# Norm statistics by one operation per tile, roots by Newton's steps on VectorE, and histogram planes in 8 wide operations

**Profiler page.** How to read it: one execution, slowest core, us unless ns; L and a number is a source line. 1 busy time by engine, 2 the same in 40 slices (tenths; PEclk the granted TensorE clock), 3 DMA queues, 4 the chain that set the end, 5 groups by cost and what they waited for, 6 DMA issues and landing times.

```text
span 768.0 us, 10609 instructions
## 1 busy us (share of the span) xinstructions
PE 592.5 (77%) x3788; PEld 383.1 (50%) x3788; DVE 515.4 (67%) x1336; ACT 253.6 (33%) x743; POOL 263.4 (34%) x253
## 2 busy tenths in 40 slices
PE   3688778699989898998731507688845699999995
PEld 2355555478778696966621403464634333333331
DVE  4766765768799999987765269592364545565554
ACT  4533321521331212154000002533354545554541
POOL 5300000418888888877775051300052000000000
PEclk9957988555788988899555557855985689999999
DMA  7000000101301111121111040000000000000000
GB/s 202 4 1 1 0 1 13 42 18 20 42 20 21 21 21 20 21 50 37 22 8 7 6 79 1 0 0 1 1 1 1 1 0 1 15 0 15 1 14 15
DMA packets 22428, 14.23 MB, mean 19 GB/s; under 512 B 12557, under 2 KB 19684, under 8 KB 22116
## 3 DMA queue, kind: packets, MB, share of 16 engines
q1 hardware_dynamic: 17764, 12.03, 6.4%
q0 software_dynamic: 4608, 1.48, 2.7%
HBM read 11.79 MB, written 1.71 MB: 18 GB/s over the span
## 4 chain that ended last, share of the span: by engine, by line
PE 42%; POOL 28%; DVE 14%; issue 9%; ACT 3%; DMA 2%; POOLq 0%; DVEq 0%
POOL gs L534 26%; PE PS L1157 8%; PE PS L1127 8%; PE PS L841 4%; PE PS L822 3%; PE PS L1136 3%; PE PS L1066 2%; PE PS L859 2%; PE PS L833 2%; PE PS L924 2%; PE PS L868 1%; PE PS L813 1%; DMA xca<-in_x_dram 1%; POOL red L517 1%; ACT sq L595 1%
## 5 line engine op out<-in xcount | busy, mean ns | idle before, releaser
L534 POOL DMA_INDIRECT gs<-table_s_dram,idx x144 | 201.7, 1401 | 45.0 <-issue 43.6
L1783 DVE TENSOR_TENSOR big<-big,PS 128x512 f32<-128x512 f32 x88 | 56.4, 684 | 52.2 <-PE PS L1136 52.2
L516 POOL TENSOR_SCALAR red<-red 128x8 f32<-128x8 f32 x20 | 6.5, 326 | 224.2 <-ACT sq L595 223.6
L965 PE MATMUL PS<-big 128*128 128x128 fp8e4 x1024 | 74.1, 247 | 12.0 <-DVE big L1543 12.0
L965 PEld LDWEIGHTS PS<-big 128*128 128x128 fp8e4 x1024 | 73.0, 114 | 14.9 <-DVE big L1543 14.9
L1127 PE MATMUL PS<-xca,keys 64*128 64x512 f32 x256 | 68.9, 658 | 5.1 <-ACT big L759 5.1
L759 ACT ACTIVATE big<-PS,cols 128x512 f32<-128x512 f32 x88 | 53.4, 688 | 57.4 <-PE PS L1127 57.4
L1543 DVE TENSOR_SCALAR big<-oute 128x256 int32<-128x256 int32 x256 | 59.2, 400 | 0.5 <-PE PS L965 0.2
L949 PE MATMUL PS<-big,msg 128*120 128x276 bf16 (+49 forms) x218 | 34.4, 320 | 30.0 <-issue 30.0
L595 ACT ACTIVATE sq<-xn 128x64 f32<-128x64 f32 x160 | 38.4, 241 | 30.4 <-DVE xn L1315 21.2
L988 PE MATMUL PS<-w,xn 128*128 128x64 f32 x256 | 47.6, 346 | 0.0
(11 more groups left out here) (301 smaller groups left out, 1068.8 us busy)
## 6 DMA issues: line engine op xcount, KB each, us to landing
hiT<-rows_dram SPq DMA_DIRECT2D x12, 256.0 KB, 3.2
gs<-table_s_dram,idx POOLq DMA_INDIRECT x144, 2.6
big<-in_L_ffn_edge_index_dram SPq DMA_DIRECT2D x1, 2048.0 KB, 12.3
big<-rows_dram SPq DMA_DIRECT2D x6, 256.0 KB, 3.4
xca<-in_x_dram SPq DMA_DIRECT2D x1, 1024.0 KB, 8.4
keys<-in_L_ffn_W_dram SPq DMA_DIRECT2D x2, 512.0 KB, 6.6
out_dram<-big SPq DMA_DIRECT2D x8, 128.0 KB, 2.5
dst_all<-in_L_ffn_W_dram SPq DMA_DIRECT2D x1, 512.0 KB, 8.8
```

The source lines that it names most:

```text
L534: nc.gpsimd.indirect_dma_start(gs[:, n % RB, j, :], None, table_s, bass.IndirectOffsetOnAxis(idx_s[:, c:c + 1], axis=0)).then_inc(sem(f"ro ...
L965: ins = mm(count_acc, codes[:, 0, q, :], codes[:, 1, q, :], start=False, stop=False, skip_group_check=True)
L1783: V.tensor_tensor(h, h, PS[:, 3 + m % 2, :], ALU.mult).then_inc(sem("h1_gated"), 1)
```

**Timings so far.**

| | before |
|---|---|
| median of 3 runs | 772.25 us |
| the profiled execution's own time | 770.03 us |
| span of its profile | 768.0 us |
| granted TensorE clock, mean | 0.781 |
| TensorE busy | 592.5 us (77%) |
| VectorE busy | 515.4 us (67%) |
| ScalarE busy | 253.6 us (33%) |
| GpSimd busy | 263.4 us (34%) |
| chain that ended last | PE 42%, POOL 28%, DVE 14%, issue 9%, ACT 3%, DMA 2% |

**Computes.**

```python
x = x + conv0(ln_c(x))                 # linear attention, 8 heads
t = to_tokens(x)
t = t + ffn0(ln_t(t), edges)           # GAT over 262144 edges gives gates of 4 experts
x = from_tokens(t)
x = x + conv1(ln_c(x))                 # rmsnorm, linear attention 4 heads, rmsnorm of its output
t = to_tokens(x)
t = t + ffn1(ln_t(t))                  # 8 experts, top 2
# in the GAT: LayerNorm over 16 values of each node; edges of the last node are many
# (indices are clamped), so they are counted per source node (a histogram)
def ln(v):     return (v - mean(v)) / sqrt(var(v) + eps)
def rmsnorm(v, g): return v * rsqrt(sum(v * v) + 1e-12) * g * 64 ** 0.5
```

**Patch.** For the four layer norms (`ln0`, `ln1`, `ln2`, `ln4`) VectorE takes the statistics of each tile with one `bn_stats`, joins the even and odd halves for all 32 tiles at once, takes the inverse root of all 32 by an integer first guess and three Newton steps, and writes each normed tile with one subtract-and-multiply. The root of the norm over the GAT's sums and the rmsnorm after the second attention use the same steps; for the latter ScalarE squares 8 tiles in one operation and VectorE sums them, and VectorE scales tile by tile. GpSimd's roots and ScalarE's squares with accumulation are gone. In the histogram, the shift that makes the words covers 1024 words in one operation instead of 4 x 256, and the planes are made by 8 operations of 1024 words instead of 32 of 256. GpSimd's `pick` table is started after the sums are read, without a root ahead of it.

```diff
-            def inverse_roots(stage, scale, eps):
-
-                for q in range(NQ):
-                    pool.wait_ge(sem("ln_sq"), rounds_before(stage) + q + 1)
-                    ss, var, r = (red[:, k, QT * q:QT * (q + 1)] for k in (0, 2, 3))
-                    pool_step(nc.gpsimd.tensor_scalar(var, ss, scale, eps, ALU.mult, ALU.add))
-                    nc.gpsimd.tensor_tensor(r, var, mhalf[:, 0:QT], ALU.pow).then_inc(sem("ln_rstd"), 1)
...
-            pool.wait_ge(sem("gat_var"), 1)
-            nc.gpsimd.tensor_tensor(red[:, 3, :], red[:, 2, :], mhalf[:, :], ALU.pow).then_inc(sem("gat_rstd"), 1)
-
+            pool.wait_ge(sem("sums_made"), 1)
+            pool.wait_ge(sem("sums_read"), 1)
             nc.gpsimd.memset(pick[:, :, :], 0.0).then_inc(sem("pick_steps"), 1)
...
-            squares("ln3r")
-            squares("ln4")
+            for q in range(NQ):
+                T8 = slice(QT * q, QT * (q + 1))
+                act.wait_ge(sem("z_made"), q + 1)
+                nc.scalar.activation(sq[:, T8, :], xn[:, T8, :], ACT.Square).then_inc(sem("z_squared"), 1)
...
-                pe.wait_ge(sem("planes_made"), 32 * (c + 1))
+                pe.wait_ge(sem("planes_made"), 8 * (c + 1))
...
+            def inverse_root(v, r, h, t):
+
+
+                then(V.tensor_scalar(h, v, -0.5, None, ALU.mult))
+                then(V.tensor_scalar(r.bitcast(I32), v.bitcast(I32), -0.5, float(0x5f3759df), ALU.mult, ALU.add))
+                for _ in range(3):
+                    then(V.tensor_tensor(t, r, r, ALU.mult))
+                    then(V.tensor_tensor(t, t, h, ALU.mult))
+                    then(V.scalar_tensor_tensor(out=r, in0=t, scalar=1.5, in1=r, op0=ALU.add, op1=ALU.mult))
+
+            def layer_norm(stage, ready, scale, eps):
+
                 for q in range(NQ):
                     ready(q)
-                    sums(q, xt, stage)
+                    for t in range(QT * q, QT * (q + 1)):
+                        ins = V.bn_stats(bst[:, t, :], xt[:, t, :])
+                then(ins)
+                odd, mean, var, r, h, tmp = (red[:, k, :] for k in range(6))
+                V.tensor_tensor(mean, bst[:, :, 1], bst[:, :, 4], ALU.add)
+                V.tensor_tensor(var, bst[:, :, 2], bst[:, :, 5], ALU.add)
+                then(V.tensor_tensor(odd, bst[:, :, 1], bst[:, :, 4], ALU.subtract))
+                then(V.scalar_tensor_tensor(out=odd, in0=odd, scalar=C / 4.0, in1=odd, op0=ALU.mult, op1=ALU.mult))
+                V.tensor_scalar(mean, mean, 0.5, None, ALU.mult)
+                then(V.tensor_tensor(var, var, odd, ALU.add))
+                then(V.tensor_scalar(var, var, scale, eps, ALU.mult, ALU.add))
+                inverse_root(var, r, h, tmp)
                 for q in range(NQ):
-                    scaled(q, stage, f"{stage}_xn")
-                    if after:
-                        after(q)
+                    for t in range(QT * q, QT * (q + 1)):
+                        ins = V.tensor_scalar(xn[:, t, :], xt[:, t, :], mean[:, t:t + 1], r[:, t:t + 1], ALU.subtract,
+                                              ALU.mult)
+                    ins.then_inc(sem(f"{stage}_xn"), 1)
...
-                for k in range(4):
-                    V.tensor_tensor(words[:, k, :], ones_i[:, :].broadcast_to([P, HC]), words[:, k, :],
-                                    ALU.logical_shift_left).then_inc(sem("words_made"), 1)
...
+                flat = words[:, :, :].rearrange("p k n -> p (k n)")
+                V.tensor_tensor(flat, ones_i[:, :].broadcast_to([P, 4 * HC]), flat, ALU.logical_shift_left)\
+                    .then_inc(sem("words_made"), 1)
...
-                for d in range(2):
-                    for h in range(2):
-                        for w in range(8):
-                            V.tensor_scalar(planes[:, d, :, h, w], words[:, 2 * d + h, :], abs(6 - w), 0x40404040,
-                                            ALU.logical_shift_left if w <= 6 else ALU.logical_shift_right,
-                                            ALU.bitwise_and).then_inc(sem("planes_made"), 1)
+                for w in range(8):
+                    V.tensor_scalar(planes[:, :, :, :, w].rearrange("p d n h -> p d h n"),
+                                    words[:, :, :].rearrange("p (d h) n -> p d h n", h=2), abs(6 - w), 0x40404040,
+                                    ALU.logical_shift_left if w <= 6 else ALU.logical_shift_right,
+                                    ALU.bitwise_and).then_inc(sem("planes_made"), 1)
...
-            V.tensor_scalar(red[:, 2, :], red[:, 0, :], 1.0 / F0, LN_EPS, ALU.mult, ALU.add).then_inc(sem("gat_var"), 1)
-            dve.wait_ge(sem("gat_rstd"), 1)
+            then(V.tensor_scalar(red[:, 2, :], red[:, 0, :], 1.0 / F0, LN_EPS, ALU.mult, ALU.add))
+            inverse_root(red[:, 2, :], red[:, 3, :], red[:, 4, :], red[:, 5, :])
...
+            for q in range(NQ):
+                T8 = slice(QT * q, QT * (q + 1))
+                dve.wait_ge(sem("z_squared"), q + 1)
+                ins = V.tensor_reduce(red[:, 2, T8], sq[:, T8, :], X, ALU.add)
+            then(ins)
+            then(V.tensor_scalar(red[:, 2, :], red[:, 2, :], RMS_EPS, None, ALU.add))
+            inverse_root(red[:, 2, :], red[:, 7, :], red[:, 4, :], red[:, 5, :])
 
             def add_attention1(q):
-                scaled(q, "ln3r", "z_scaled")
-                dve.wait_ge(sem("z_scaled"), q + 1)
                 T8 = slice(QT * q, QT * (q + 1))
-                then(V.tensor_tensor(sq[:, T8, :], xn[:, T8, :], bc(go1[:, :], 1, QT), ALU.mult))
+                for t in range(QT * q, QT * (q + 1)):
+                    ins = V.scalar_tensor_tensor(out=sq[:, t, :], in0=xn[:, t, :], scalar=red[:, 7, t:t + 1], in1=go1[:, :],
+                                                 op0=ALU.mult, op1=ALU.mult)
+                then(ins)
                 then(V.tensor_tensor(xt[:, T8, :], xt[:, T8, :], sq[:, T8, :], ALU.add))
 
-            layer_norm("ln4", add_attention1)
+            layer_norm("ln4", add_attention1, 1.0 / C, LN_T_EPS)
```

More of the change, by code:

```diff
@@ L157, in metaformer @@
         blocks = sb("blocks", [P, P])
-        mhalf = sb("mhalf", [P, NT])
+        bst = sb("bst", [P, NT, 6])
         wkv0 = sb("wkv0", [P, 4, C])
@@ L306, in qe @@
             return big[:, 4096 + 512 * (u % 4):4096 + 512 * (u % 4 + 1)].rearrange("p (k d) -> p k d", d=HEAD_DIM)
-        def rounds_before(stage):
-            return NQ * ("ln0", "ln1", "ln2", "ln3r", "ln4").index(stage)
         def chunks_before(stage):
@@ L466, in _ @@
             nc.gpsimd.memset(keys[:, 2 * GC + CC + EC:], 0.0).then_inc(sem("pad_made"), 1)
-            nc.gpsimd.memset(mhalf[:, :], -0.5).then_inc(sem("zeros_made"), 1)
             pool.wait_ge(sem("const0"), 4)
@@ L502, in split_weights @@
                 nc.gpsimd.memset(rsc[:, 0, 0:1], 0.0).then_inc(sem("weights_split"), 1)
[L504 to L509, removed]
-            def inverse_roots(stage, scale, eps):
-                for q in range(NQ):
-                    pool.wait_ge(sem("ln_sq"), rounds_before(stage) + q + 1)
-                    ss, var, r = (red[:, k, QT * q:QT * (q + 1)] for k in (0, 2, 3))
-                    pool_step(nc.gpsimd.tensor_scalar(var, ss, scale, eps, ALU.mult, ALU.add))
-                    nc.gpsimd.tensor_tensor(r, var, mhalf[:, 0:QT], ALU.pow).then_inc(sem("ln_rstd"), 1)
-            pool.wait_ge(sem("zeros_made"), 2)
-            inverse_roots("ln0", 1.0 / C, LN_C_EPS)
-            inverse_roots("ln1", 1.0 / C, LN_T_EPS)
             pool.wait_ge(sem("score_max"), 1)
@@ L575, in _ @@
                     .then_inc(sem("pick_steps"), 1)
-            inverse_roots("ln2", 1.0 + RMS_EPS / C, RMS_EPS * LN_C_EPS)
             split_weights()
-            inverse_roots("ln3r", 1.0, RMS_EPS)
-            inverse_roots("ln4", 1.0 / C, LN_T_EPS)
         @block.scalar
@@ L589, in _ @@
                                PS[:, q % 2, :].rearrange("p (t c) -> p t c", c=C)).then_inc(sem("xt_made"), 1)
[L590 to L598, removed]
             act.wait_ge(sem("weights_turned"), 3)
@@ L665, in _ @@
             row_copy(0)
-            squares("ln1")
             channel_major("ln1")
@@ L734, in _ @@
             nc.scalar.activation(sc[:, 2, :, 0:NE0], sc[:, 1, :, 0:NE0], ACT.Exp).then_inc(sem("gate_exp0"), 1)
-            squares("ln2")
             channel_major("ln2", gn1[:, 0:1])
@@ L1308, in edges_ready @@
                 rows_of(a, b)
[L1311 to L1322, removed]
@@ L1324, in layer_norm @@
-            def layer_norm(stage, ready, after=None):
+            def inverse_root(v, r, h, t):
[5 more added lines that the diff above has]
+                    then(V.scalar_tensor_tensor(out=r, in0=t, scalar=1.5, in1=r, op0=ALU.add, op1=ALU.mult))
@@ L1325, in layer_norm @@
+            def layer_norm(stage, ready, scale, eps):
                 for q in range(NQ):
                     ready(q)
-                    sums(q, xt, stage)
```

(48 more changed lines are left out.)

**Outcome.** Run time went up by 2.4%.

The changed kernel takes 790.52 us (median) against 771.33 us for the kernel before, a ratio of 1.0239 with a 95% interval from 1.0159 to 1.0318: about 18 us slower. Executions of one kernel differ (760.76 to 780.59 us before, 780.53 to 802.76 us after), the longer ones at a lower mean granted clock of TensorE, so every ratio here is taken over each kernel's shorter executions (it is not the quotient of the medians), and stages are compared by their traces.

What follows compares the result with a forecast made beforehand. The edge loop's waits were taken to run through GpSimd's gathers, held up by VectorE's planes. The sum was 772.25 - 18.5 (planes) + 2 (norms) = 755.7 us; predicted 755.5, range 745 to 768.

Steps and rivals of the forecast that it cites:

- the gain in the planes: Edge loop's histogram: eight operations of 1024 words take 5.0 us, 2.3 less per chunk, 18.5 us over eight chunks.
- the sum that made the norms nearly even: All norms and roots: gains and losses about cancel; together they lose 2 us.
- The shorter word shift helps VectorE only.: Edge loop's histogram: the shorter word shift was to help VectorE only; no gain was counted for it.
- the first norm: First layer norm: gains 2 us, since power and squares paced it.
- the second: Second norm: the scaling of 32 tiles now comes after all roots, 2 us lost.
- the third: Third norm: called even, with no gain or loss.
- the last pair: Pair of norms at the end, 25 us before: 5 us longer, with 32 x 130 ns of writing.
- the GAT root: Root over the GAT's sums: GpSimd's 5.49 us becomes 2.7 in eleven dependent steps, a gain of 3.
- a slower kernel only through planes that lose their rate: Edge loop: planes drop to one word per cycle, still blocking gathers, 74 us instead of 58.7; about 789 us; slower 0.12.
- the 189: Edge loop: 144 gathers at their 1.31 us pace without planes would take 189 us, where the loop takes some 244.

**Why the prediction was wrong.**

A gain of 16.5 us was forecast (755.7 us by its sum); the kernel became about 18 us slower. The main cause is the norms: with the change to the norms alone the kernel took 1.0176 times the time before (interval 1.0080 to 1.0273), some 13.6 us, while with the change to the histogram alone it took 0.9994 times (0.9940 to 1.0047). Both steps of the forecast failed: the gain in the planes, and the sum that made the norms nearly even.

1. **"Eight operations of 1024 words take 5.0 us per chunk instead of 7.3."** This was the whole of the forecast gain, 18.5 us, and it measured zero: 7.33 us against 7.34. The step that failed was to read 229 ns for 256 words as 133 ns of words and 96 ns of overhead. An operation of 1024 words takes 916 ns of its stretch (7.33 us by 8), four times the 229 (7.34 us by 32), or 0.895 ns per word at either width, so the 229 ns held no overhead that wider operations save. (A single one lasts longer, 400 and 1058 ns on average: in the queue the next starts before the last has ended.) That rate belongs to the scattered write, every sixteenth word of the code table. With each plane written to consecutive words, which loses the histogram's meaning, one operation took 660 ns and a chunk 5.28 us.

2. **"The shorter word shift helps VectorE only."** It harmed the gathers. Before, the shift of 4 x 256 words took 1.43 us, and one gather ran beside it (1.18 us) and ended 0.1 us after the first operation of the planes had begun; the next one was then held to the planes' end. The shift of 1024 words takes 1.23 us; the gather starts 0.39 us into it, the planes catch it, and it takes 8.33 us instead of 7.05. The gathers' stretch grew from 244.1 to 251.7 us, and with the narrow shift put back alone it was 242.7. The ratio of whole times shows less of this: with the histogram part alone its interval allows 3.6 us more at most, where the trace has 5.7 us in the gathers. Executions at nearly the same granted clock (0.788 to 0.793) put the cost at some 4 us, by an estimate (765.7 to 768.5 us against 760.3 to 763.9), but these are few, and its size in the whole time stays open.

3. **"The norms about cancel, 2 us lost."** By the traces they lose 15: nothing at the first norm (a gain of 2 was forecast), 2.9 us around the second (2 forecast), 4.3 at the third (none), 9.7 at the last pair (5), less 2.2 gained at the GAT root (3 forecast). With the norms alone changed the same stages show the same losses (2.8, 4.3 and 9.7 us, less 2.1). The direction at the last pair (the rmsnorm and the layer norm between the second attention's output and the first logits matmul) was right, and so was the mechanism. GpSimd's roots and ScalarE's squares had run beside VectorE; now VectorE does nearly all of it as one queue, busy 30.9 us of 35 around this stage instead of 19.4 of 26. What was mis-sized most is the writing of 32 normed tiles: 226 ns each, 7.2 us, not 130 ns and 4.2 us, which is 3.0 of the 4.7 us by which the last pair was missed. The joining of the statistics' halves with the second root (3.7 us against 4.2) and the groups (3.4 against 3.2) were sized about right; the rest lies in terms that the forecast did not list.

   Taking out the three Newton steps of each root, which leaves the norms inexact, shortened the last pair from 32.4 to 28.4 us; so the 9 dependent operations of each root (192 ns long) cost their full 0.226 us from start to start, 2.0 us per root, and two roots lie in that stage. Two wide operations per group for the scaling and two for the writing, instead of eight narrow ones each, shortened it to 29.65 us. Set against the 9.7 us by which the stage grew, that is 4.0 and 2.8 us, if the two add, which was not tried. What is left, 2.9 us, is about the size of the sums of squares (2.4 us on VectorE, which ScalarE's accumulation had given before); that part is argued only.

   The third norm was called even without a reason. What it lost is a start: no tile can now be written before the statistics of all 32 are in. The first write begins 5.6 us after the expert sums end, the first group of 8 tiles takes 1.88 us, and TensorE's transposes follow at 7.5 us. Before, the squares and roots of three of the four groups were done before the last sum ended, a group of 8 tiles was scaled in 0.69 us, and the transposes began at 3.0 us. That is 4.5 us, about the whole loss. From there TensorE and ScalarE paced the stage: without the Newton steps it fell by 1.8 us, but with wide writes by only 0.6 us.

   The Trainium skill, in "VectorE: DVE Perf Modes", in the section on the TRN2 errata, says that a latency is exposed between instructions and that many small tiles pay it per tile. The traces agree for operations of 64 words: of its stretch each takes 139 ns as statistics, 205 as a scaling and 226 as a write, where two operations of 512 words write eight tiles in 1.33 us instead of 1.81. They don't for the planes, where 256 and 1024 words cost the same per word.

4. **What held.** The gathers bound the loop and the planes hold them: when the planes were written consecutively, the gathers' busy time fell from 209.4 to 150.9 us, their stretch from 251.7 to 192.4, near the 189 that the forecast had from their pace without planes, and the kernel took 735.57 us in one execution; the chain of waits there then ran through VectorE and TensorE. The forecast named a slower kernel only through planes that lose their rate (789 us); the time came out near there by coincidence, for the planes kept their rate.

**What to carry to other kernels.**

One size of an operation does not tell its time per word from its overhead, and another operation's split need not hold for it. Before counting on saved overhead, look for a second size or another access pattern of the same operation: time that a strided write sets, as in these planes, does not shrink by merging. Work moved onto the engine that a stage waits for can cost its full sum there, and relieving other engines need not give it back: ScalarE's busy time fell by 36 us and GpSimd's by 39 here, and the kernel got slower. And where another engine slips its work into a gap, shortening the gap by 0.2 us can cost it an operation's time: here seven gathers were held some 8.3 us instead of 7.1.

**What the runs showed of the hardware.**

VectorE's planes with scattered writes hold a GpSimd gather to the end of their stretch of 7.3 us, over 32 operations as over 8, while the shift (a two-input operation) lets one through in 1.18 us. With consecutive writes of the same words, at 0.64 ns per word, gathers pass at 1.0 us each, and in the stretch shown only one was held, 0.65 us, about one operation. What in the scattered write keeps GpSimd out between operations was not tried and stays open. The Trainium skill, "SBUF — State Buffer", section "Who interferes with whom", says that VectorE in a two-port mode and GpSimd exclude each other and that the later one blocks fully for the whole instruction. The hold of 0.65 us agrees with one instruction; a hold over 8 or 32 instructions is more than the page says, and the gathers that run unheld beside like instructions with consecutive writes show less blocking than it says.

An operation of 64 words per partition took 226 ns of its stretch (7.22 us by 32) with two per-partition scalars, 205 (1.64 us by 8) with one and a second tensor, and 139 (1.11 us by 8) as statistics; the trace doesn't say what of the difference the scalars make.
